# Sixteen products and minima of the first hyperbolic tile, moved from the attention block into the projection block

## The chip, the cores and the metric
One Trainium2 chip, all 8 of its cores. Each core takes one of 4 batches; the two cores of a batch run the same work up to the last stage, which each does for its half of the rows. The metric is the device time of the slowest core, in microseconds.

## The reference
A transformer layer on x of shape (4, 2048, 256). Attention with 16 heads of 16 columns: 6 ordinary heads, 4 hyperbolic ones, 6 with normalized queries and keys, all causal; then a soft mixture of 16 experts. What the change touches is the softmax of the hyperbolic heads:

```python
tq = jnp.sqrt(1.0 / curv + jnp.sum(q * q, axis=-1, keepdims=True))
tk = jnp.sqrt(1.0 / curv + jnp.sum(k * k, axis=-1, keepdims=True))
inner = jnp.einsum('bhtd,bhsd->bhts', q, k) - tq * jnp.swapaxes(tk, -1, -2)
arg = jnp.maximum(-curv * inner, 1.0 + 1e-07)
dis = jnp.sqrt(1.0 / curv) * jnp.arccosh(arg)
scores = 1.0 / (eps + dis) + _causal_bias(...)
return jnp.einsum('bhts,bhsd->bhtd', jax.nn.softmax(scores, axis=-1), v)
```

The softmax subtracts the largest score of each row. It belongs to the least `arg` of the row, and this least value over the allowed keys is what the moved products and minima find.

## The kernel before, in words
Three blocks follow each other, each with its own list of instructions for every engine, and a barrier between two of them.

**Projection** (`block_project`). 16 rows of tiles of 128 tokens, in 4 groups of 4. For each, x is normalized, turned (TensorE, L915), projected to q, k and v (L929, L932), rotated, scaled, and q and k are split into three bfloat16 parts (high and middle on ScalarE L815 and L820, low on VectorE L695). `turn_parts` transposes the parts, queries (L946) then keys (L951), in one PSUM bank each; VectorE copies the queries (L703; ScalarE does for every fourth, L833), ScalarE the keys (L827). The work is software-pipelined over six steps m: in step m group m is projected, group m - 1 is split, group m - 2 is turned. In steps 4 and 5 nothing is left to project, and TensorE only turns tiles 8 to 11 and 12 to 15. A turn waits for the copies of the one before, its bank being single.

SyncE's queue: `store_parts` writes a group's parts to DRAM when all its copies are made (4 DMAs, L418); after group 1's, in its step 3, it issues `load_first_queries` (9 DMAs, L399: queries 0 to 511 of the upper eight heads, stacked as 102 rows from the parts, on the semaphore `q_first[1]`); the keys for them (`k_loaded[0][1]`, L388) came a step earlier. The store of group 3 is the first thing of the attention block, followed by the keys of tile 1, 18 query loads for the second tiles (the normalized heads', then the hyperbolic heads'), and more keys and queries.

**Attention** (`block_attend`). A hand-made order of slots. Each slot s has one pair of heads of a plain tile: scores on TensorE (L1222, mask L1225) into one of two score banks, an exponential on ScalarE (L1373), and every second slot the value products (L1243). Between them stand tasks from `side_plan`, which go through two side banks in turn: "take" is a hyperbolic score (L1272), which VectorE reads with a maximum (L1778) into A, for GpSimd's squares (L1496) and ScalarE's root (table load L1393, square roots L1397); "chunk" is a product of 128 queries with up to 512 keys (L1260, mask L1264), of which VectorE takes a row minimum or maximum (L1766). The sixteen chunks of the hyperbolic tile 0 (4 heads by 4 rows of queries, 128, 256, 384 or 512 keys wide) have their place in slots 0 to 4: 6, 4, 2, 1 and 3 of them. Eight takes are in slots 0 to 3. The first root follows the exponential of slot 6. The minimum over all sixteen (L1770) starts a chain on GpSimd and ScalarE that ends in a transpose in slot 11 and a load of the largest scores.

The planner (`side_plan`) walks the slots; in each it places tasks of the tiles that are ready (the one due first), as much as its share of the time allows, and when no tile is ready it goes to the next slot and starts its account anew. The first hyperbolic tile is ready at slot 0, the second at slot 7 (`LOAD_SLOTS`), the two others' first tiles at slot 14. In slot 7 the first task is a chunk of the second hyperbolic tile; TensorE's list there is: scores of slot 8, this chunk; then in slot 8 the scores of slot 9.

```python
scores(0)
for s in range(SLOTS_ALL):
    some = (len(flow[s]) + 1) // 2
    if s + 1 < NSLOT:
        scores(s + 1)
    for task in flow[s][:some]:
        side_task(task)
```

**Experts** (`block_experts`). Not touched but for an unused semaphore.

Of the kernel before, what the change touches and what calls it, by code (L numbers as in the profile page):

```python
# [11 lines left out]
ALU = mybir.AluOpType  # L12
ACT = mybir.ActivationFunctionType
AX_X = mybir.AxisListType.X
# [176 lines left out]
def side_plan(passes, where):  # L191
# [41 lines left out]
    tiles = []  # L233
    for qt in range(NQT):
        for g in (HYP_G, STD_G, MIX_G):
            pairs = MAX_HEADS[g] // 2
            due = chain[qt] if g == HYP_G else plain_slot(g, qt, 0) - 1 - pairs - rows_later(qt)
            some = [("chunk", g, qt, j, c, h) for j in range(JB) for c in range(qt + 1) for h in range(MAX_HEADS[g])]
            if g != HYP_G:
                some += [("split", g, qt)] + [("rows", g, qt, hp) for hp in range(pairs)]  # L240
            tiles.append((due, g, q_at[qt, g] + LOAD_SLOTS if qt else FIRST_SLOT[g], some))
# [67 lines left out]
def build_places(nc, ctx, k):  # L309


    def sb(name, shape, dt=F32):
        return ctx.enter_context(nc.sbuf_tensor("k_" + name, shape, dt))

    def sem(name):
        return ctx.enter_context(nc.semaphore(name))

    KS = sb("KS", [P, NQT, H, QT], BF16)
    V = sb("V", [P, NG, NT, G * PW])


    cos_keys, mix_keys = (KS[:, NQT - 1, G * g:G * g + G, :].bitcast(F32) for g in (COS_G, MIX_G))
    cos_values, mix_values = (V[:, g, :, :].rearrange("p n w -> p (n w)") for g in (COS_G, MIX_G))
    QS = sb("QS", [P, QPLACES, G, QT], BF16)
    last_mix = query_plan(hyp_passes()[1])[0][NQT - 1, MIX_G]
    assert last_mix >= QPLACES // 2
    spare = QS[:, last_mix, :, :]
    return dict(k, KS=KS, QS=QS, V=V,

                Y=sb("Y", [P, NT, C]), scale=sb("scale", [P, 1]), second=sb("second", [P, 1]), neg_max=sb("neg_max", [P, NT]),  # L330
                wproj=cos_keys[:, 0:2, :], mu=cos_keys[:, 2:4, :],
                pb=mix_keys[:, 0, :], gamma=mix_keys[:, 1, :], beta=mix_keys[:, 2, :], slot_max=mix_keys[:, 3, :],
                turned=cos_values[:, 0:DUO * C].rearrange("p (u c t) -> p u c t", u=DUO, c=2),
                proj=cos_values[:, DUO * C:2 * DUO * C].rearrange("p (u c) -> p u c", u=DUO),
                rows=mix_values[:, 0:DUO * C].rearrange("p (u c) -> p u c", u=DUO),
                turned_x=mix_values[:, DUO * C:2 * DUO * C].rearrange("p (u c t) -> p u c t", u=DUO, c=2),
                pb3=spare[:, 0, 0:C], ones3=spare[:, 1, 0:P], small=spare[:, 2, :].bitcast(F32),
                out_stored=sem("out_stored"), front_loaded=sem("front_loaded"), mu_moved=sem("mu_moved"),
                k_loaded=[[sem(f"k_loaded{qt}_{half}") for half in range(2)] for qt in range(NQT)],
                q_first=[sem(f"q_first{half}") for half in range(2)],  # L340
                q_loaded=[sem(f"q_loaded{i}") for i in range(QPLACES)],
                parts_stored=[sem(f"parts_stored{i}") for i in range(2)])
# [62 lines left out]
FAC = 9  # L405


def turned_parts(k):


    return k["KS"][:, 1:3, :, :].rearrange("p i (q a) t -> p i q a t", q=2)
# [15 lines left out]
def block_project(nc, k, d, inputs):  # L427
# [4 lines left out]
    with ctx:  # L432
# [6 lines left out]
        def sem(name):  # L439
# [42 lines left out]
            sem, ["sc_done", "hi_done", "r_done", "mid_done", "lo_done", "aug_done", "tq_done", "tk_done",  # L482
                  "evq_done", "evk_done"])
        parts_stored = k["parts_stored"]
        ones_made, mu_step, mu_psum, mu_root = map(
            sem, ["ones_made", "mu_step", "mu_psum", "mu_root"])
        FILLED = 5 + N_HYP
        const_made, curv_loaded, inv_made = map(sem, ["const_made", "curv_loaded", "inv_made"])
        zero = sb("zero", [P, P])
# [5 lines left out]
        with nc.Block() as block:  # L495
# [30 lines left out]
            def _(pool):  # L526
# [62 lines left out]
                    g.tensor_scalar(F[:, :, 1, 12 + h], F[:, :, 1, 12 + h], k["curv"][:, h:h + 1], -1.0,  # L589
                                    ALU.mult, ALU.mult).then_inc(filled, 1)  # L590
                pool.wait_ge(filled, FILLED)
                g.memset(ones[:, :], 1.0).then_inc(ones_made, 1)
                for m in range(NGRP + 1):
                    now, old = m * U, (m - 1) * U
                    if m < NGRP:
# [18 lines left out]
            def _(dve):  # L614
# [83 lines left out]
                def evacuate(i):  # L698
                    m, u = group_of(i)
                    dve.wait_ge(tq_done, i + 1)  # L700
                    if m >= 2 and u == 0:
                        dve.wait_ge(parts_stored[m % 2], 16 * PART_DMAS * (m // 2))
                    v.tensor_copy(TS[0:2 * HW3, m % 2, 0, :, u * P:(u + 1) * P],  # L703
                                  tq_bank[0:2 * HW3, :].rearrange("p (a t) -> p a t", t=P)).then_inc(evq_done, 1)

                def mu_lengths(part):


# [18 lines left out]
                for m in range(NGRP + 2):  # L727
# [11 lines left out]
                        factors(m - 1)  # L739
                    if m >= 2:  # L740
                        evacuate(out)
                    if m < NGRP:
                        rotate(now + 1)
                    if mid:
# [1 line left out]
                            scaled(old + u)  # L746
                    if m >= 2:
                        evacuate(out + 1)
                    if m < NGRP:
                        rotate(now + 2)  # L750
                    if m + 2 < NGRP:
# [3 lines left out]
                        low(old + 1)  # L755
                    if m >= 2:
                        evacuate(out + 2)
                    if mid:
                        low(old + 2)
                    if m < NGRP:  # L760
                        rotate(now + 3)
                    if mid:
                        low(old + 3)

            @block.scalar
            def _(act):
# [139 lines left out]
            def _(pe):  # L906
# [29 lines left out]
                def turn_parts(i):  # L936
# [15 lines left out]
                                          k["identb"][:, :])  # L952
                    ins.then_inc(tk_done, 1)

                pe.wait_ge(const_made, 5)
                turn(0)
                turn(1)
                for m in range(NGRP + 2):
# [5 lines left out]
                        pe.wait_ge(mu_root, 1)  # L964
                    if m >= 2:
                        turn_parts(out)
                    if m < NGRP:
                        turn(now + 2)
                        project(now + 1)
                    if m >= 2:  # L970
                        turn_parts(out + 1)
                    if m < NGRP:
                        turn(now + 3)
                        project(now + 2)
                    if m >= 2:
                        turn_parts(out + 2)
                    if m + 1 < NGRP:
                        turn(now + U)
                    if m == 1:

                        pe.wait_ge(ones_made, 1)
                        pe.wait_ge(mu_step, 1)
                        for c in range(2):
                            ins = t.matmul(tk_bank[:, :].bitcast(F32)[:, 0:SLOTS], ones[:, :], mu_sq[:, c, :],
# [5 lines left out]
                        turn(now + U + 1)  # L990
                    if m >= 2:
                        turn_parts(out + 3)

# [8 lines left out]
def block_attend(nc, k, d):  # L1002
# [26 lines left out]
    with ctx:  # L1029
        def sb(name, shape, dt=F32):  # L1030
            return ctx.enter_context(nc.sbuf_tensor("b_" + name, shape, dt))
# [10 lines left out]
        M = sb("M", [P, G, QT])  # L1042
        OS = sb("OS", [P, 2, QT])
        RZ = sb("RZ", [P, 2, JB * G])
        mxp = sb("mxp", [P, JB * G, NQT])
        mrow = sb("mrow", [P, JB * G])
        mres = sb("mres", [P, JB * G])
        mparts = sb("mparts", [P, 2, JB * G, 3], BF16)
        mhyp = sb("mhyp", [P, NT, G])
        hw = sb("hw", [P, 2, JB, G])  # L1050

        MT = M[0:G * JB, 0, 0:P]

        KS, QS, V, Y = k["KS"], k["QS"], k["V"], k["Y"]


        turned, turned_x, proj, rows = k["turned"], k["turned_x"], k["proj"], k["rows"]
# [48 lines left out]
        with nc.Block() as block:  # L1106
# [553 lines left out]
            def _(dve):  # L1660
                v = nc.vector
                dve.sem_inc(os_ready, TWO)
                dve.sem_inc(side_free, TWO)

                for bank in obank:
                    v.memset(bank[:, :], 0.0).then_inc(banks_filled, 1)

# [155 lines left out]
def block_experts(nc, k, d):  # L1823
# [15 lines left out]
    with ctx:  # L1839
# [6 lines left out]
        def sem(name):  # L1846
# [58 lines left out]
            sem, ["x_loaded", "w_experts", "filled", "yt_psum", "yt_ready", "ao_psum", "l_psum", "xnt_psum",  # L1905
                  "xnt_ready"])
        (top_copied, logits_dve, logits_act, own_ready, own_first, own_max_ready, weights_summed, x2_own,
         pool_step, mean_ready, stats_done) = map(sem, ["top_copied", "logits_dve", "logits_act", "own_ready", "own_first",
                                        "own_max_ready", "weights_summed", "x2_own", "pool_step", "mean_ready",
                                        "stats_done"])  # L1910
# [687 lines left out]
```

## Time and profile before

| what | us |
|---|---|
| median of 3 runs (lowest, highest) | 837.15 (836.82, 852.79) |
| the profiled execution | 837.63 |
| its span on core 3, the slowest | 835.8 |
| its spans on the other cores | 825.3 to 834.5 |

The profiled execution took 1.8 us more than the span from the first to the last instruction of its slowest core. All times in the rows below are microseconds from the start of that span.

### The profile page before, as it was taken

The page shows a single profiled execution, that of the slowest core. Times are in us where ns is not written, and L with a number is a line of the kernel's source. Part 1 is how long each engine was busy: PE and PEld are TensorE (multiplying, and loading weights), DVE is VectorE, ACT ScalarE, POOL GpSimd, SP SyncE. Part 2 cuts the span into 40 slices and gives each one's busy share as a digit, 9 for nine tenths or more (in the row PEclk, how much of TensorE's full clock was granted, in tenths as well). Part 3 has the DMA queues.
Part 4 walks back from the last instruction along what each step waited for, and adds up shares of the span by engine and source line. Part 5 has one row for each costly group of instructions (what it writes and reads, how often), then busy time and mean ns, then how long its engine had stood idle before and what let it go on. Part 6 is the DMA issues. An engine that isn't in the chain of part 4 may idle for free. (4 is left out here: it accounts for less than half of the span.)

```text
span 835.8 us, 10588 instructions; the slowest of 8 cores (825.3 to 835.8 us)
## 1 busy us (share of the span) xinstructions
PE 649.2 (78%) x3632; PEld 265.7 (32%) x3632; DVE 519.0 (62%) x1035; ACT 686.7 (82%) x810; POOL 627.9 (75%) x529
## 2 busy tenths in 40 slices
PE   4968477888888788887788888878887767677785
PEld 2535342222222222222123222222233322223664
DVE  3887745576667776577567577576575633423784
ACT  3547655989999998999999899898999889977444
POOL 3646815579869678979857767978899999695785
PEclk9979667898789998599899799688699987989798
DMA  4003577585000002000000001020000000000701
GB/s 132 26 1 91 141 199 145 117 158 114 14 22 1 21 1 71 21 1 21 0 1 1 1 1 51 0 57 1 13 13 1 13 13 1 13 0 1 140 0 51
DMA packets 36227, 34.94 MB, mean 42 GB/s; under 512 B 7694, under 2 KB 35406, under 8 KB 35662
## 3 DMA queue, kind: packets, MB, share of 16 engines
q1 hardware_dynamic: 36174, 34.27, 17.2%
q8 instruction: 29, 0.48, 0.2%
q14 instruction: 24, 0.20, 0.1%
HBM read 26.23 MB, written 8.03 MB: 41 GB/s over the span
## 5 line engine op out<-in xcount | busy, mean ns | idle before, releaser
L1766 DVE TENSOR_REDUCE b_mxp<-b_side 128x1 f32<-128x512 f32 (+3 forms) x400 | 229.6, 607 | 129.0 <-PE b_side L1260 84.1
L1373 ACT ACTIVATE b_E<-b_score 128x1024 f32<-128x1024 f32 (+1 forms) x240 | 210.8, 894 | 34.3 <-PE b_score L1225 22.4
L1222 PE MATMUL b_score<-k_QS,k_KS 102*128 102x512 bf16 (+1 forms) x480 | 154.1, 394 | 70.9 <-ACT b_E L1373 67.2
L1496 POOL TENSOR_TENSOR b_EH<-b_A 128x1024 f32<-128x1024 f32 (+3 forms) x80 | 130.4, 1638 | 102.9 <-DVE b_A L1778 102.8
L1260 PE MATMUL b_side<-k_KS,k_QS 102*128 102x512 bf16 (+3 forms) x400 | 153.9, 407 | 47.8 <-DVE b_mxp L1766 29.0
L1512 POOL TENSOR_TENSOR b_A<-b_A,b_M 128x1024 f32<-128x1024 f32 (+3 forms) x80 | 161.1, 2030 | 22.8 <-ACT b_A L1420 12.0
L1502 POOL TENSOR_TENSOR b_A<-b_A,b_EH 128x1024 f32<-128x1024 f32 (+3 forms) x80 | 160.4, 2036 | 2.6 <-ACT b_EH L1397 2.5
L1243 PE MATMUL b_out<-b_E,k_V 128*17 128x512 f32 (+1 forms) x960 | 132.0, 626 | 0.4 <-ACT b_E L1373 0.4
L1778 DVE TENSOR_SCALAR b_A<-b_side 128x512 f32<-128x512 f32 (+1 forms) x160 | 95.6, 632 | 32.1 <-PE b_side L1272 30.8
L1260 PEld LDWEIGHTS b_side<-k_KS,k_QS 102*128 102x128 bf16 x400 | 40.1, 103 | 183.7 <-DVE b_mxp L1766 110.9
L1222 PEld LDWEIGHTS b_score<-k_QS,k_KS 102*128 102x128 bf16 x480 | 42.8, 105 | 161.8 <-ACT b_E L1373 118.1
L1410 ACT ACTIVATE b_A<-b_A,k_eps_dis,k_root 128x1024 f32<-128x1024 f32 (+1 forms) x80 | 87.8, 1150 | 0.0
L1404 ACT ACTIVATE b_A<-b_A 128x1024 f32<-128x1024 f32 (+3 forms) x80 | 70.9, 931 | 9.4 <-POOL b_A L1502 9.4
L1428 ACT ACTIVATE b_A<-b_A 128x2048 f32<-128x2048 f32 (+3 forms) x40 | 66.0, 1655 | 4.7 <-POOL b_A L1517 3.2
L1272 PE MATMUL b_side<-k_QS,k_KS 102*128 102x512 bf16 (+1 forms) x160 | 56.6, 384 | 9.2 <-DVE b_mxp L1766 2.4
L1397 ACT ACTIVATE b_EH<-b_EH,k_m_one 128x2048 f32<-128x2048 f32 (+1 forms) x32 | 60.6, 1941 | 0.2
L1225 PE MATMUL b_score<-k_neg_upb,k_identb 128*128 128x128 bf16 x192 | 43.4, 244 | 0.0
L1423 ACT ACTIVATE b_A<-b_A 128x4096 f32<-128x4096 f32 x12 | 43.4, 3615 | 0.0
L561 POOL TENSOR_TENSOR k_Y<-k_KS 128x256 f32<-128x256 f32 x16 | 18.2, 1140 | 30.1 <-DVE k_KS L649 30.1
L929 PE MATMUL a_qk<-i_w,a_xT 128*128 128x512 f32 x64 | 35.7, 687 | 3.6 <-ACT a_xT L787 3.5
L1243 PE MATMUL b_out<-b_A,k_V 128*17 128x512 f32 (+3 forms) x320 | 37.5, 543 | 0.7 <-ACT b_A L1428 0.7
L1272 PEld LDWEIGHTS b_side<-k_QS,k_KS 102*128 102x128 bf16 x160 | 15.8, 100 | 49.5 <-DVE b_A L1778 15.5
(285 smaller groups left out, 958.9 us busy)
## 6 DMA issues: line engine op xcount, KB each, us to landing
parts<-k_KS SPq DMA_DIRECT2D x8, 768.0 KB
k_QS<-parts SPq DMA_DIRECT2D x72, 64.0 KB
b_M<-m_dram SPq DMA_DIRECT2D x4, 1024.0 KB, 5.4
k_KS<-parts SPq DMA_DIRECT2D x8, 384.0 KB
i_X<-x SPq DMA_DIRECT2D x4, 512.0 KB, 5.3
k_KS<-parts SPq DMA_DIRECT2D x8, 256.0 KB
c_w<-w SPq DMA_DIRECT2D x4, 512.0 KB, 6.7
k_QS<-parts SPq DMA_DIRECT2D x12, 128.0 KB
```

Source lines behind the costliest of these rows:

```text
L1222: ins = t.matmul(score[half][:, x, c0:QT], keys(g, h, kb * P, P), stack[0:KROWS, h, c0:QT], start=True, stop=not masked)
L1243: ins = t.matmul(obank[hyp][32 * h:32 * h + PW, c0:QT], V[:, g, kb, PW * h:PW * h + PW], probs[:, h, c0:QT], start=(kb == 0), stop=(kb == ...
L1260: ins = t.matmul(out[:, 0:wide], queries(g, qt)[0:KROWS, h, j * P:(j + 1) * P], keys(g, h, c * QT, wide), start=True, stop=not diag)
L1272: ins = t.matmul(out[:, c0:QT], keys(HYP_G, h, kb * P, P), queries(HYP_G, qt)[0:KROWS, h, c0:QT], start=True, stop=True)
L1373: a.activation(E[:, n % 2, 2 * half:2 * half + 2, c0:QT], score[half][:, :, c0:QT], ACT.Exp).then_inc(e_ready, 1)
L1404: a.activation(x, x, ACT.Ln).then_inc(ln2_done, 1)
L1410: ins = a.activation(x, x, ACT.Ln, bias=k["eps_dis"][:, :], scale=k["root"][:, h:h + 1])
L1496: g_.tensor_tensor(hyp_tile(EH, n, half), x, x, ALU.mult).then_inc(sq_done, 1)
L1502: g_.tensor_tensor(x, x, hyp_tile(EH, n, half), ALU.add).then_inc(sum_pool, 1)
L1512: ins = g_.tensor_tensor(x, x, M[:, hh, c0:QT], ALU.subtract)
L1766: v.tensor_reduce(mxp[:, j * G + h, c:c + 1], src[:, 0:wide], AX_X, ALU.min if g == HYP_G else ALU.max).then_inc(side_free, 1)
L1778: v.tensor_scalar(A[:, u // 2 % 2, u % 2, h, c0:QT], src[:, c0:QT], ARG_MIN, None, ALU.max).then_inc(side_free, 1)
```

## The change
The planner leaves the first hyperbolic tile out. A function `chunk(i)` of TensorE and one of VectorE in the projection block make its sixteen products and minima, in steps 4 and 5, behind the turns: none behind turn 8, then 1, 1 and 2 behind turns 9, 10 and 11, and 3 behind each of turns 12 to 15. They use six PSUM banks of the projections, in turn. VectorE does each minimum behind its own query copy of that step (in step 4 ahead of the low parts that follow), and the minimum over all sixteen at the end of the block. The tiles `mxp` and `mhyp` now live through both blocks. The attention block counts its semaphore `least_done` up once at its start.

```diff
+            if (g, qt) == (HYP_G, 0):
+                continue
...
+CHUNKS_AT = (0, 1, 1, 2, 3, 3, 3, 3)
+def first_chunks(m, u):
+    at = U * (m - NGRP) + u
+    return range(sum(CHUNKS_AT[:at]), sum(CHUNKS_AT[:at + 1])) if m >= NGRP else range(0)
...
+        chunk_bank = xt_bank + qk_bank + v_bank
...
             @block.vector
+                def chunk(i):
+                    j, h = divmod(i, G)
+                    dve.wait_ge(chunk_psum, i + 1)
+                    v.tensor_reduce(k["mxp"][:, i, 0:1], chunk_bank[i % len(chunk_bank)][:, 0:(j + 1) * P], AX_X, ALU.min
+                                    ).then_inc(chunk_free, 1)
...
                     if mid:
                             scaled(old + u)
                     if m >= 2:
                         evacuate(out + 1)
+                    for i in first_chunks(m, 1):
+                        chunk(i)
...
                         low(old + 1)
                     if m >= 2:
                         evacuate(out + 2)
+                    for i in first_chunks(m, 2):
+                        chunk(i)
...
                     if mid:
                         low(old + 3)
+                    for i in first_chunks(m, 3):
+                        chunk(i)
+                dve.wait_ge(chunk_free, JB * G)
+                v.tensor_reduce(k["mhyp"][:, 0:JB, :].rearrange("p j h -> p (j h)"), k["mxp"][:, :, 0:1], AX_X, ALU.min)
...
             @block.tensor
+                def chunk(i):
+                    j, h = divmod(i, G)
+                    bank = chunk_bank[i % len(chunk_bank)]
+                    if i == 0:
+                        pe.wait_ge(k["k_loaded"][0][1], 16 * K_DMAS)
+                        pe.wait_ge(k["q_first"][1], 16 * Q_DMAS)
+                        pe.wait_ge(rot_done, NT)
+                        pe.wait_ge(sq_done, NT)
+                        pe.wait_ge(v_ready, NT)
+                    if i >= len(chunk_bank):
+                        pe.wait_ge(chunk_free, i - len(chunk_bank) + 1)
+                    wide = (j + 1) * P
+                    t.matmul(bank[:, 0:wide], k["QS"][0:KROWS, FIRST_PLACE[HYP_G], h, j * P:wide],
+                             k["KS"][0:KROWS, 0, G * HYP_G + h, 0:wide], start=True, stop=False)
+                    t.matmul(bank[:, j * P:wide], k["pos_upb"][:, :], k["identb"][:, :], start=False, stop=True
+                             ).then_inc(chunk_psum, 1)
...
                     if m >= 2:
                         turn_parts(out + 1)
+                    for i in first_chunks(m, 1):
+                        chunk(i)
...
                     if m >= 2:
                         turn_parts(out + 3)
+                    for i in first_chunks(m, 3):
+                        chunk(i)
...
+                dve.sem_inc(least_done, 1)
```

## Rows read from the trace of the kernel before

**Rows 1.** The page: busy us of each engine, its share of the span, instructions.
```profile
PE 649.2 (78%) x3632; PEld 265.7 (32%) x3632; DVE 519.0 (62%) x1035; ACT 686.7 (82%) x810; POOL 627.9 (75%) x529
```

**Rows 2.** Two stretches: us, busy of PE, PEld, DVE, ACT, POOL, clock, DMA share, GB/s.
```profile
117.40:136.90 19.50, 17.59 (x96) 6.46 (x96) 12.55 (x25) 5.22 (x7) 6.71 (x4) 0.65 0.76 184
...
200.00:300.00 100.00, 83.80 (x484) 24.67 (x483) 68.87 (x126) 96.88 (x93) 76.69 (x56) 0.91 0.06 20
```

**Rows 3.** Timeline of SyncE's queue: start, us of issuing, what.
```profile
94.70 4.73 SPq L418 DMA_DIRECT2D parts<-k_KS  x4
99.47 6.22 SPq L399 DMA_DIRECT2D k_QS<-parts  x9
107.87 12.88 SPq L418 DMA_DIRECT2D parts<-k_KS  x8
```

**Rows 4.** Half microseconds of core 3, columns as in rows 2.
```profile
106.50:107.00 0.50, 0.19 (x2) 0.00 (x1) 0.00 (x0) 0.50 (x2) 0.00 (x0) 0.50 0.64 88
107.00:107.50 0.50, 0.47 (x5) 0.50 (x6) 0.00 (x0) 0.50 (x1) 0.00 (x0) 0.50 0.35 43
...
108.00:108.50 0.50, 0.50 (x7) 0.50 (x7) 0.37 (x1) 0.00 (x0) 0.00 (x0) 0.50 0.23 55
...
109.00:109.50 0.50, 0.50 (x5) 0.50 (x6) 0.00 (x0) 0.50 (x1) 0.00 (x0) 0.50 0.96 270
```

**Rows 5.** Timeline of TensorE, the turns 10, 12 and 15.
```profile
100.18 1.06 PE L946 MATMUL a_tq<-k_identb,a_ST 128*102 128x128 bf16 x8 [1.09 <-DVE k_KS L703]
...
107.89 1.06 PE L951 MATMUL a_tk<-k_identb,a_ST 128*102 128x128 bf16 x8
...
114.00 0.65 PE L951 MATMUL a_tk<-k_identb,a_ST 128*102 128x128 bf16 x8 [0.66 <-ACT k_KS L827]
```

**Rows 6.** Timeline of VectorE, the last low part.
```profile
105.74 0.69 DVE L695 TENSOR_TENSOR a_ST<-a_QKS,a_ST 128x512 bf16<-128x512 f32 x1 [0.16 <-ACT a_ST L820]
```

**Rows 7.** Timeline of ScalarE, copies of keys 11 and 15.
```profile
106.78 1.02 ACT L827 COPY k_KS<-a_tk 102x1024 bf16<-102x1024 bf16 x1
...
114.75 1.03 ACT L827 COPY k_KS<-a_tk 102x1024 bf16<-102x1024 bf16 x1
```

**Rows 8.** Timelines of all engines in the opening of the attention block.
```profile
117.49 0.39 PE L1222 MATMUL b_score<-k_QS,k_KS 102*128 102x512 bf16 x1 [2.84 <-DVE b_out L1666]
...
122.84 0.15 PEld L1222 LDWEIGHTS b_score<-k_QS,k_KS 102*128 102x128 bf16 x1
...
123.70 0.26 PEld L1272 LDWEIGHTS b_side<-k_QS,k_KS 102*128 102x128 bf16 x2 [0.17 <-DVE b_mxp L1766]
...
129.09 1.91 PE L1243 MATMUL b_out<-b_E,k_V 128*17 128x512 f32 x8
...
136.93 1.28 ACT L1393 ACT_TABLE_LOAD   x1
...
137.59 0.38 PE L1260 MATMUL b_side<-k_KS,k_QS 102*128 102x512 bf16 x1
...
145.28 1.01 ACT L1373 ACTIVATE b_E<-b_score 128x1024 f32<-128x1024 f32 x1
```

**Rows 9.** VectorE's groups by form, 117 to 137 us: count, busy, mean ns, idle before.
```profile
L1778 DVE TENSOR_SCALAR b_A<-b_side 128x512 f32<-128x512 f32 x8 | 5.2, 686 | 3.9 <-PE b_side L1272 3.9
L1766 DVE TENSOR_REDUCE b_mxp<-b_side 128x1 f32<-128x512 f32 x4 | 2.6, 692 | 0.5 <-PE b_side L1264 0.5
L1766 DVE TENSOR_REDUCE b_mxp<-b_side 128x1 f32<-128x384 f32 x4 | 2.1, 556 | 1.7 <-PE b_side L1264 1.5
L1766 DVE TENSOR_REDUCE b_mxp<-b_side 128x1 f32<-128x256 f32 x4 | 1.7, 425 | 0.3 <-PE b_side L1264 0.2
L1766 DVE TENSOR_REDUCE b_mxp<-b_side 128x1 f32<-128x128 f32 x4 | 1.1, 290 | 0.6 <-PE b_side L1264 0.6
```

**Rows 10.** Timeline of SyncE's queue, loads of the second tiles' queries.
```profile
125.80 8.11 SPq L399 DMA_DIRECT2D k_QS<-parts  x18
```

More of the change, by code:

```diff
@@ L324, in build_places @@
     QS = sb("QS", [P, QPLACES, G, QT], BF16)
+    mxp, mhyp = sb("mxp", [P, JB * G, NQT]), sb("mhyp", [P, NT, G])
     last_mix = query_plan(hyp_passes()[1])[0][NQT - 1, MIX_G]
@@ L327, in build_places @@
     spare = QS[:, last_mix, :, :]
-    return dict(k, KS=KS, QS=QS, V=V,
+    return dict(k, KS=KS, QS=QS, V=V, mxp=mxp, mhyp=mhyp,
                 Y=sb("Y", [P, NT, C]), scale=sb("scale", [P, 1]), second=sb("second", [P, 1]), neg_max=sb("neg_max", [P, NT]),
@@ L484, in block_project @@
         parts_stored = k["parts_stored"]
-        ones_made, mu_step, mu_psum, mu_root = map(
-            sem, ["ones_made", "mu_step", "mu_psum", "mu_root"])
+        mu_step, mu_psum, mu_root = map(sem, ["mu_step", "mu_psum", "mu_root"])
+        chunk_psum, chunk_free = map(sem, ["chunk_psum", "chunk_free"])
+        chunk_bank = xt_bank + qk_bank + v_bank
         FILLED = 5 + N_HYP
@@ L591, in _ @@
                 pool.wait_ge(filled, FILLED)
-                g.memset(ones[:, :], 1.0).then_inc(ones_made, 1)
+                made(g.memset(ones[:, :], 1.0))
                 for m in range(NGRP + 1):
@@ L741, in _ @@
                         evacuate(out)
+                    for i in first_chunks(m, 0):
+                        chunk(i)
                     if m < NGRP:
@@ L966, in _ @@
                         turn_parts(out)
+                    for i in first_chunks(m, 0):
+                        chunk(i)
                     if m < NGRP:
@@ L971, in _ @@
                         turn_parts(out + 1)
+                    for i in first_chunks(m, 1):
+                        chunk(i)
                     if m < NGRP:
@@ L976, in _ @@
                         turn_parts(out + 2)
+                    for i in first_chunks(m, 2):
+                        chunk(i)
                     if m + 1 < NGRP:
@@ L979, in _ @@
                     if m == 1:
-                        pe.wait_ge(ones_made, 1)
+                        pe.wait_ge(const_made, 6)
                         pe.wait_ge(mu_step, 1)
@@ L992, in _ @@
                         turn_parts(out + 3)
+                    for i in first_chunks(m, 3):
+                        chunk(i)
 NTILE = NG * NQT
@@ L1044, in block_attend @@
         RZ = sb("RZ", [P, 2, JB * G])
-        mxp = sb("mxp", [P, JB * G, NQT])
         mrow = sb("mrow", [P, JB * G])
@@ L1048, in block_attend @@
         mparts = sb("mparts", [P, 2, JB * G, 3], BF16)
-        mhyp = sb("mhyp", [P, NT, G])
         hw = sb("hw", [P, 2, JB, G])
@@ L1054, in block_attend @@
         KS, QS, V, Y = k["KS"], k["QS"], k["V"], k["Y"]
+        mxp, mhyp = k["mxp"], k["mhyp"]
         turned, turned_x, proj, rows = k["turned"], k["turned_x"], k["proj"], k["rows"]
@@ L1907, in block_experts @@
         (top_copied, logits_dve, logits_act, own_ready, own_first, own_max_ready, weights_summed, x2_own,
-         pool_step, mean_ready, stats_done) = map(sem, ["top_copied", "logits_dve", "logits_act", "own_ready", "own_first",
-                                        "own_max_ready", "weights_summed", "x2_own", "pool_step", "mean_ready",
-                                        "stats_done"])
+         pool_step, mean_ready) = map(sem, ["top_copied", "logits_dve", "logits_act", "own_ready", "own_first",
+                                        "own_max_ready", "weights_summed", "x2_own", "pool_step", "mean_ready"])
         (step_done, var_ready, log_ready, rstd_ready, xs_ready, xn_ready, len_ready, len_inverse, scale_ready) = map(
```

## The prediction
> **What bounds the kernel now.** I read the page's busy times first, then a split of the span into long stretches, and then the timelines of each engine around the change. The page shows the reader that ScalarE is the busiest engine [rows 1]. In the stretches this becomes sharper: from 200 to 300 us ScalarE works 96.9 of 100 us, but from 117.4 to 136.9 us, the opening of the attention block, only 5.2 of 19.5 [rows 2]. So a shift of ScalarE's work in the opening should stay to the end, while ScalarE's own load there costs nothing. In that opening TensorE is busy 17.6 us at a mean clock of 0.65 (mostly the lower of its two levels, 1.2 GHz), VectorE 12.6 us. What the opening produces is the first root of ScalarE: its table load at 136.93 [rows 8].
>
> The other end of the change is the close of the projection block. The SyncE timeline shows what happens there: the turned parts of group 1 are stored from 94.70, the nine loads of the first queries that the new products read are issued from 99.47 to 105.69, and the store of group 2 is issued at 107.87 [rows 3].
>
> **What is removed.** Sixteen products, sixteen masks and sixteen minima go from slots 0 to 4 of the attention block. VectorE loses 2.6 + 2.1 + 1.7 + 1.1 = 7.5 us of minima [rows 9]. The planner places nothing else there: with the tile gone no tile is ready before slot 7 (the next hyperbolic one has its queries from slot 7 on), and from slot 7 the plan is computed from the same remaining tiles, so every later slot keeps its tasks; 16 tasks fewer keep the parity of the two side banks.
>
> What is left on TensorE up to the scores of slot 6, from the starts in the timeline at the lower clock: a slot's two scores with masks take 0.86 us at 384 columns (122.84 to 123.70), so about 1.06, 1.06, 0.86, 0.86, 0.64, 0.64 and 0.43 for slots 0 to 6, together 5.5; eight takes of the hyperbolic scores at about 0.42 are 3.4; the value products of two key blocks 1.91 and about 1.2 [rows 8]. The sum is 12 us after 117.49, so 129.5 (there GpSimd's and VectorE's parts are done: its eight takes of 0.69 us, [rows 9], are 5.2), and the table load then comes at about 130.2 instead of 136.93: a gain of 6.7 us. If the clock rose in the middle of the opening, as it does at its end, about 3 us less would be needed: a gain of 9.7.
>
> A second limit stops the gain short. SyncE issues 18 query loads for the second tiles of queries from 125.80 to 133.91 [rows 10], and the first product that needs them, at 137.59 [rows 8], is queued on TensorE ahead of the scores of slot 9. They have therefore landed by 137.6 and not before 133.9; I take 137.2, the end, since the next product starts almost there and the queue is full. These loads hang on the start of the attention block, whose gain does not move them. From 137.2 one product (0.6) and the scores of slot 9 (1.0) lead to an exponential of ScalarE at 139.0, which now starts at 145.28 [rows 8]. So the opening can give 6.2 to 6.3 us relative to the block's start, even if its own work shrinks by 9.7. Were the loads down at 133.9, the full 9.7 could be had. I take 6.3.
>
> **What is added, and where.** The first product is put behind the turn of the tenth part (number 9, counting from 0) and ahead of number 10. It waits for the keys, for the first queries and for the last projections. Number 10's turn now starts at 100.18 [rows 5]; the queries have not been fully issued until 105.69. When do they land? In half microseconds the share of the DMA engines falls from 0.64 (from 106.5) over 0.35 (107.0) to 0.23 (108.0), and is up at 0.96 at 109.0 with the packets of the next store [rows 4]. So the last of these loads lands between 107.5 and 109.5. I take 108.5: the tail reaches into the time of the store, but the store itself will be issued later and not be in its way. Behind the waiting product stand on TensorE all six remaining turns; behind its minimum on VectorE stand the low parts of group 3; behind the turns, ScalarE's copies and, in the end, SyncE's store.
>
> Step by step from 108.5, with 0.4 for a product and its mask, 1.94 for the two halves of a turn at the lower clock, 0.6 for a low part or a query copy of VectorE [rows 6] and 0.9 to 1.0 for a copy of ScalarE [rows 7]:
> - product 0 until 108.9, turn 10 until 110.9; ScalarE copies its keys until 112.0, makes the two middle parts left (1.1) until 113.1, copies queries 11 until 114.1 and keys 11 until 115.0. Turn 11, product 1, and products 2 and 3 lie beside this.
> - turn 12's second half can start at 115.1; it starts at 107.89 now [rows 5]. That is 7.2 later. The rest of the stall of 8.7 is absorbed, since middle and low parts that came late before are ready.
> - from there VectorE has the longest queue: the minima 4 to 6 (1.15), copy (0.6), 7 to 9 (1.3), copy (0.6), 10 to 12 (1.5) and 13 to 15 (1.9), at 0.29, 0.42, 0.56 and 0.69 each by width [rows 9] less some 0.1 of overlap, begun at about 116.0 when product 4 is there, then 0.3 for the last minimum over all sixteen. It ends at 123.4; ScalarE's last copy, now until 115.78 [rows 7], would end at 122.3.
>
> The block ends at 123.4 instead of 115.78, 7.6 later; with some ten semaphore hops not counted I take **8.0** late. With the landing at 107.5 or 109.5 it is 7 or 9.
>
> **Sum.** Late by 8.0, gained 6.3: **+1.7 us**. By ScalarE's own arrival (8.0 - 6.7) it would be +1.3, so both limits agree. From 145 us on everything stands as now relative to that exponential, with the DMAs for the largest scores needed only later. The profiled execution took 837.6 us, 835.8 of it the span; 837.6 + 1.7 = 839.3, and it lies 0.5 above the median of the runs shown, 837.15. I forecast **839.0 us**, no change that can be told: 2% (16.7 us) is about what a measurement of this kernel can tell from none.
>
> A page of the Trainium skill speaks the other way. Perfetto Trace Analysis, Optimization Strategy, says that where the most contended engine changes between regimes, interleaving the regimes may improve the time. The trace shows two such regimes here (VectorE and TensorE against ScalarE's idle opening; a closing projection block with gaps), so by that rule the moved work would be nearly free and the first rival below would be the likely one. I give it less, because the row of the query loads [rows 3] puts the data behind the place.
>
> **Rivals.**
> 1. The moved work fits the gaps (not slower). If the queries were down when TensorE arrives, only products 2 and 3 and the closing minima would count: about 1.0 + 0.5 = 1.5 late, against 6.3 gained: 837.6 - 4.8 = 832.8. For it: VectorE and ScalarE wait in the closing turns. Against it: issue until 105.69, arrival at about 99. A half way to it: a landing at 107.5 with loads for the second tiles down earlier, 7 - 9.7 = -2.7, 834.9.
> 2. TensorE stays at its lower clock in the closing turns (slower). After about 8 us of idleness all sixteen products and twelve half turns run at 0.5. Then every turn from 12 on costs 1.94 plus 1.0 to 1.6 of products, and TensorE replaces VectorE as the bound: from the end of turn 12 at 116.1, three turns are 5.8 and the four groups of products 1.0 + 1.2 + 1.4 + 1.6, so 127.1, and the last minima end at 128.1: 12.3 late. It decides where the clock rises later than about turn 13. For it: the clock is 0.50 here in the row at 109.0 [rows 4]. Against it: in the kernel before it rises by 114, where the last half turn takes 0.65 instead of 1.06 [rows 5], with TensorE no more densely used than it would be from 108.5 on. Time: 837.6 + 12.3 - 6.3 = 843.6. The Trainium skill, TensorE: Matmul & The Clock Gate, Why this matters for your kernels, advises against idle gaps between bursts, as the engine falls back to the lower clock; here it would only keep it there.
> 3. The shift is lost in slack later on. ScalarE still idles 3.1 us from 200 to 300 [rows 2], so all of the 1.7 may vanish: 837.6.
>
> **How the numbers follow.** Forecast with its bounds (7 to 9 late, 6.3 gained, rival 3 included: 837 to 841) 0.55; rival 1 with its half way 0.2; rival 2, in part or whole, 0.2; others 0.05. Without the outer half of rivals 1 and 2 the range is 833.5 to 845.5. Faster by over 2% would need 16.7 us, more than ScalarE's whole idle time in the opening, 14.3 us [rows 2]: 0.01. Slower by over 2% needs both rival 2 and a further wait: 0.03. Within: 0.96.
>
> **What would show it.** In the changed profile: a gap of TensorE of 8 to 9 us ahead of the first product, ended by a DMA; turn 10 at about 109; the first score of the attention block at 125 to 126 instead of 117.49; from there to the table load 10 to 13 us instead of 19.4; the first product of slot 7 as late as the block's start; a wait of ScalarE ahead of the exponential of slot 9; no minima in slots 0 to 4. It is wrong if turn 10 starts before 105, if the first score comes later than 130, or if the table load keeps its distance from the first score.

## The result, and the profile after

The changed kernel took 841.88 us (median of 6 runs, 840.18 to 843.91) beside 837.7 for the one before (median of 6). The ratio is 1.0038, with a 95% interval of 1.0020 to 1.0057: 3.2 us slower, clear of zero and far inside 2%. The two medians lie 4.2 us apart, the two profiled executions 3.7 (841.32 beside 837.63). The forecast was 839.0, +1.7 on the profiled execution, with a range from 833.5 to 845.5. Core 7 is the slowest of the profiled execution. On cores 0 to 3 this execution had a mean granted clock of 0.76 to 0.81 from 160 to 180 us, where the kernel before had 0.91 to 1.00, and three of these cores lose 1.8 to 2.9 us there.

```profile
span 839.5 us, 10590 instructions; the slowest of 8 cores (829.4 to 839.5 us)
PE 645.5 (77%) x3632; PEld 265.3 (32%) x3632; DVE 515.8 (61%) x1035; ACT 687.4 (82%) x810; POOL 626.8 (75%) x529
```

The page alone says nothing: each engine is busy within 4 us of [rows 1]. The timelines do. TensorE on core 7 of the changed kernel (start, duration, what, and in brackets the idle time ahead):

```profile
96.92 1.06 PE L975 MATMUL a_tq<-k_identb,a_ST 128*102 128x128 bf16 x8 [1.40 <-DVE k_KS L716]
97.78 1.06 PE L980 MATMUL a_tk<-k_identb,a_ST 128*102 128x128 bf16 x8
109.51 0.27 PE L998 MATMUL a_xt<-k_KS,k_QS 102*128 102x128 bf16 x1 [10.67 <-issue]
...
109.74 1.06 PE L975 MATMUL a_tq<-k_identb,a_ST 128*102 128x128 bf16 x8
...
115.69 1.06 PE L980 MATMUL a_tk<-k_identb,a_ST 128*102 128x128 bf16 x8
...
126.65 0.61 PE L1277 MATMUL b_score<-k_QS,k_KS 102*128 102x512 bf16 x1 [3.40 <-DVE b_out L1722]
```

Behind turn 9 TensorE stands still for 10.67 us. The view names "issue" and not a DMA as what it waited for; the next two views point at the query loads, and the experiments settle it. Turn 10, which started at 100.18 before, comes at 109.74, turn 12's second half at 115.69 instead of 107.89 [rows 5]. SyncE's queue and the DMA engines on the same core:

```profile
99.22 6.21 SPq L402 DMA_DIRECT2D k_QS<-parts  x9
115.68 14.07 SPq L430 DMA_DIRECT2D parts<-k_KS  x8
129.79 5.04 SPq L391 DMA_DIRECT2D k_KS<-parts  x6
134.88 8.10 SPq L402 DMA_DIRECT2D k_QS<-parts  x18
```
```profile
106.00:107.00 1.00, 0.00 (x0) 0.00 (x0) 0.00 (x0) 0.00 (x0) 0.00 (x0) 0.50 0.72 90
107.00:108.00 1.00, 0.00 (x0) 0.00 (x0) 0.00 (x0) 0.00 (x0) 0.00 (x0) 0.50 0.28 57
108.00:109.00 1.00, 0.00 (x0) 0.00 (x0) 0.00 (x0) 0.00 (x0) 0.00 (x0) 0.50 0.09 29
109.00:110.00 1.00, 0.49 (x5) 0.42 (x6) 0.08 (x1) 0.00 (x0) 0.00 (x0) 0.50 0.00 0
```

The windows (columns as in [rows 2]) show that no engine works while the last packets of the query loads pass; it is so from 104 us on, and product 0 starts at 109.51. The tail is long although no store stands in its way: the store of group 2, at 107.87 in [rows 3], is issued at 115.68. VectorE's end of the block:

```profile
109.92 0.29 DVE L722 TENSOR_REDUCE k_mxp<-a_xt 128x1 f32<-128x128 f32 x1 [10.14 <-PE a_xt L1000]
...
123.34 1.28 DVE L722 TENSOR_REDUCE k_mxp<-a_qk 128x1 f32<-128x512 f32 x2
124.66 0.18 DVE L792 TENSOR_REDUCE k_mhyp<-k_mxp 128x16 f32<-128x16 f32 x1
```

VectorE now ends the block at 124.84, a microsecond behind ScalarE's last copy. Then ScalarE in the opening of the attention block, to be laid beside [rows 8]:

```profile
125.17 1.28 ACT L1399 ACT_TABLE_LOAD   x1 [1.37 <-PEq L508]
...
136.85 1.28 ACT L1448 ACT_TABLE_LOAD   x1
...
145.82 1.02 ACT L1428 ACTIVATE b_E<-b_score 128x1024 f32<-128x1024 f32 x1 [0.52 <-PE b_score L1277]
147.84 1.03 ACT L1428 ACTIVATE b_E<-b_score 128x1024 f32<-128x1024 f32 x1 [0.99 <-PE b_score L1277]
```

(PEq is the sequencer of TensorE, which takes part in the barrier.) From the opening table load to the first root's it is 11.7 us, where the profile before has 20.8 on core 3 and 21.0 on core 7. The granted clock rises in the middle of this opening, at about 131.9 us, 6.7 us behind the opening table load. The kernel before stayed at the lower level until about 131.5 on core 3, 15.4 us behind its own. The changed kernel, columns as in [rows 2]:

```profile
130.00:131.00 1.00, 1.00 (x6) 0.55 (x5) 0.72 (x2) 0.25 (x2) 0.20 (x1) 0.50 0.86 259
131.00:132.00 1.00, 1.00 (x6) 0.46 (x5) 0.86 (x2) 0.59 (x1) 1.00 (x1) 0.55 0.65 201
132.00:133.00 1.00, 1.00 (x11) 0.22 (x9) 0.96 (x2) 0.75 (x1) 1.00 (x2) 1.00 0.86 183
```

Behind the first root the waits of the changed kernel from 100 to 165 us (in all, times, longest) name what is new, and TensorE's timeline has the two of them on the query loads:

```profile
PE b_score L1277 <- DMA k_QS<-parts: 5.1, 1, 5.1
...
POOL b_A L1567 <- DMA b_M<-m_dram: 3.5, 1, 3.5
...
PE b_side L1315 <- DMA k_QS<-parts: 1.1, 1, 1.1
```
```profile
142.22 1.01 PE L1277 MATMUL b_score<-k_QS,k_KS 102*128 102x512 bf16 x2 [5.07 <-DMA k_QS<-parts]
144.34 0.59 PE L1315 MATMUL b_side<-k_KS,k_QS 102*128 102x512 bf16 x1 [1.12 <-DMA k_QS<-parts]
```

The first and third are the second tiles' queries, which TensorE wants for slot 8's scores and slot 7's product; only the part that reaches ScalarE costs time (0.52 and 0.99 above, where 0 and 0.24 stood, at slots 9 and 10). GpSimd's wait for the largest scores shows on core 7 alone.

The cores start their work up to 4 us apart and not in the same order in two executions, so all kernels below are compared from one point, the start of turn 8's query half, up to which none of them differs in the order of TensorE's work. (From turn 9 the two even kernels would look 1.4 us better than they are: two of their products stand between turns 8 and 9, and turn 9 starts 4.7 us behind turn 8 instead of 3.3.) This table has the mean over the eight cores of the profiled execution, in us later (+) or earlier (-) than in the kernel before. "Block" is the first table load of the attention block, right behind the barrier, "root 1" the table load of the first root, "root 2" the next such load (the third pair's, at slot 29; the second pair's root needs none).

| kernel | block | root 1 | root 2 | root 2 less block | time beside before |
|---|---|---|---|---|---|
| the change | +9.5 | +0.1 | +2.8 | -6.7 | 1.0038 (1.0020 to 1.0057) |
| products late | +3.9 | -5.3 | -3.3 | -7.1 | 0.9975 (0.9953 to 0.9998) |
| queries early | +1.5 | -8.0 | -6.3 | -7.8 | 0.9950 (0.9916 to 0.9984) |
| wait alone | +7.8 | -1.8 | +0.4 | -7.4 | 1.0032 (1.0012 to 1.0051) |
| left out | -0.1 | -9.6 | -7.7 | -7.6 | 0.9947 (0.9923 to 0.9971) |
| largest first | +1.4 | -8.1 | +2.6 | +1.2 | 1.0049 (1.0028 to 1.0069) |
| second queries early | +7.7 | -1.7 | -2.2 | -9.8 | 0.9988 (0.9965 to 1.0011) |
| both | +7.5 | -1.8 | +7.7 | +0.2 | 1.0115 (1.0075 to 1.0155) |
| both, even | +10.1 | +0.7 | +9.6 | -0.6 | 1.0134 (1.0103 to 1.0164) |
| one tile early | +1.5 | -7.7 | -7.2 | -8.8 | 0.9920 (0.9884 to 0.9956) |
| even | +3.2 | -6.7 | -3.4 | -6.6 | 0.9987 (0.9952 to 1.0022) |

The differences are taken ahead of rounding. Of the change's +2.8 at root 2, cores 4 to 7 alone show +1.8.

### The profile page after: what moved, and what is told of

It reads as the page before. It is cut to its first block and busy times, and to the rows that moved or that the text cites. A ratio compares the mean times of both kernels' runs of the same rounds, so it can differ in the third digit from the quotient of the medians.

```text
span 839.5 us, 10590 instructions; the slowest of 8 cores (829.4 to 839.5 us)
## 1 busy us (share of the span) xinstructions
PE 645.5 (77%) x3632; PEld 265.3 (32%) x3632; DVE 515.8 (61%) x1035; ACT 687.4 (82%) x810; POOL 626.8 (75%) x529
## 5 line engine op out<-in xcount | busy, mean ns | idle before, releaser
L1822 DVE TENSOR_REDUCE k_mxp<-b_side 128x1 f32<-128x512 f32 (+3 forms) x384 | 221.8, 612 | 130.6 <-PE b_side L1315 85.8
L1315 PE MATMUL b_side<-k_KS,k_QS 102*128 102x512 bf16 (+3 forms) x384 | 148.5, 408 | 47.4 <-DVE k_mxp L1822 28.8
L1298 PE MATMUL b_out<-b_E,k_V 128*17 128x512 f32 (+1 forms) x960 | 131.5, 623 | 0.4 <-ACT b_E L1428 0.4
```

The source lines that it names most:

```text
L1298: ins = t.matmul(obank[hyp][32 * h:32 * h + PW, c0:QT], V[:, g, kb, PW * h:PW * h + PW], probs[:, h, c0:QT], start=(kb == 0), stop=(kb == ...
L1315: ins = t.matmul(out[:, 0:wide], queries(g, qt)[0:KROWS, h, j * P:(j + 1) * P], keys(g, h, c * QT, wide), start=True, stop=not diag)
L1822: v.tensor_reduce(mxp[:, j * G + h, c:c + 1], src[:, 0:wide], AX_X, ALU.min if g == HYP_G else ALU.max).then_inc(side_free, 1)
```

## The experiments

**Is it the wait, or the work?** Four kernels, each a small edit of the changed one. The first puts the products behind the last four turns, where the queries should have landed:

```diff
-CHUNKS_AT = (0, 1, 1, 2, 3, 3, 3, 3)
+CHUNKS_AT = (0, 0, 0, 0, 4, 4, 4, 4)
```

> The changed kernel with its sixteen products behind turns 12 to 15 alone, four behind each, so that the queries have landed (107.5 to 109.5 us) before TensorE comes to the first one (about 107.5). Theory A, the time is lost in the wait of the first product and all that stands behind it: the projection block ends 2 to 4 us late instead of 9 to 10, the opening of the attention block keeps its gain of 6 to 9, and the kernel is 3 to 6 us faster than the one before (832 to 835). Theory B, the time is lost to the added work itself, whose VectorE minima lengthen the closing turns wherever they stand: the block ends 8 or more late, and the kernel stays at 2 to 5 us slower than before (840 to 843).

The second leaves the products and moves the loads, from SyncE's step 3 to its step 2:

```diff
-                    if m == 3:
-                        load_first_queries(sp, k, d, 1)
                     if m == 2:
...
                         load_keys(sp, k, d, 0, 1)
+                        load_first_queries(sp, k, d, 1)
```

> The changed kernel with the nine loads of the first queries issued one step earlier, right behind the loads of the first keys (at about 88 instead of 99 us); the products stay where the change has them. Theory A (the wait): no gap of TensorE ahead of the first product, the block ends 2 to 4 us late, the kernel is 3 to 6 us faster than before (832 to 835). Theory B (the work): as slow as the changed kernel, 840 to 843.

The third and the fourth leave the products and minima out; the third keeps the wait.

```diff
-CHUNKS_AT = (0, 1, 1, 2, 3, 3, 3, 3)
+CHUNKS_AT = (0,) * 8
...
-                dve.wait_ge(chunk_free, JB * G)
+                v.memset(k["mxp"][:, :, 0:1], 2.0).then_inc(chunk_free, 1)
+                dve.wait_ge(chunk_free, 1)
...
                         turn_parts(out + 1)
+                    if m == NGRP:
+                        pe.wait_ge(k["k_loaded"][0][1], 16 * K_DMAS)
+                        pe.wait_ge(k["q_first"][1], 16 * Q_DMAS)
```

> The changed kernel without its sixteen products and minima (the least distances of the first tile are a constant 2.0), but with TensorE's wait for the keys and the first queries left at their place. Theory A: the wait alone gives most of the delay; the block ends 6 to 8 us late, and the kernel is within 838 to 841. Theory B: the wait alone is cheap, since the turns behind it have slack; the block ends at most 3 late, and the kernel is at 831 to 834.

> The changed kernel without its sixteen products and minima (a constant 2.0 in their place) and without the wait: the projection block as before, the opening of the attention block without the moved work. It measures what the removal can give at most. Both theories: the block ends within 1 us of before. If the second tiles' query loads are the floor of the opening (the prediction's second limit, 6.3 us), the kernel is 5 to 7 us faster than before (830.5 to 832.5). If the opening's own work sets it, 8 to 10 faster (827.5 to 829.5). Less than 4 would say that a later wait takes the gain.

Measured beside 836.2 of the kernel before on that chip: 834.3 with the products late, 830.66 with the queries early, 838.81 with the wait alone, 831.2 with all left out. Theory A, the wait, holds in all of them, with two sizes off: products late gains 2.1 us by its ratio where 3 to 6 were expected, and with the queries early the block is only 1.5 late where 2 to 4 were expected. The wait alone puts the block 7.8 - (-0.1) = 7.9 us later; with the queries early the same sixteen products and minima put it only 1.5 - (-0.1) = 1.6 later. Their sum is the 9.5 of the change. So the wait is shown twice, once by keeping it without the work and once by keeping the work without it. In the kernel with the wait alone the view names the DMA, on core 3:

```profile
109.77 1.06 PE L976 MATMUL a_tq<-k_identb,a_ST 128*102 128x128 bf16 x8 [10.77 <-DMA k_QS<-parts]
...
111.72 1.01 ACT L857 COPY k_KS<-a_tk 102x1024 bf16<-102x1024 bf16 x1 [9.24 <-PE a_tk L981]
```

TensorE's gap is that of the changed kernel, and ScalarE stands behind it for 9.24 us with its next copy. With the queries early, core 7 has no gap; product 0 follows turn 9 (here at 97.10) within 0.1 us:

```profile
97.10 1.06 PE L974 MATMUL a_tq<-k_identb,a_ST 128*102 128x128 bf16 x8 [0.87 <-DVE k_KS L715]
97.96 1.06 PE L979 MATMUL a_tk<-k_identb,a_ST 128*102 128x128 bf16 x8
98.81 0.31 PE L997 MATMUL a_xt<-k_KS,k_QS 102*128 102x128 bf16 x1
```

Products late costs 3.9 - 1.5 = 2.4 more than queries early. A part of it is still the wait: on all eight cores TensorE stands 0.7 to 1.4 us (1.1 in the mean) ahead of its first product, and this starts 12.2 to 13.2 us behind turn 9, as in the changed kernel (12.6 to 13.2). Core 7:

```profile
110.07 0.22 PE L998 MATMUL a_xt<-k_KS,k_QS 102*128 102x128 bf16 x1 [1.27 <-issue]
```

The rest may be the four products and minima behind each of the last turns; no run takes it apart from the clock. On cores 0 and 7, where the first products and masks take 0.22 us each as here, the block is 1.8 and 2.6 late; on the others, where a mask takes 0.31, it is 3.7 to 4.7. The granted clock at that point is 1.00 on core 0 and 0.50 on core 2. The kernel with everything left out is at -7.7 at root 2 and gains 0.53% (4.4 us) in all, so what the removal gave was short of its 9.6 at root 1 in every variant: 1.7 to 2.7 us are lost between the roots, whatever stands ahead. That was below the 5 to 7 expected, and the second question. Another 3.3 us (7.7 at root 2, 4.4 in all) are lost late: from root 2 to the ninth table load of a root the kernel with everything left out stays 7.1 to 8.2 us ahead in the mean, and at the later ones it is 5.0 to 6.0. No run looks for the cause of that part.

**Where do 2 us go between the roots?** The next kernels start from queries early. One moves the lower heads' first loads behind the largest scores:

```diff
-                load_keys(sp, k, d, 0, 0)
-                load_first_queries(sp, k, d, 0)
                 store_largest(0)
                 load_largest(0)
+                load_keys(sp, k, d, 0, 0)
+                load_first_queries(sp, k, d, 0)
```

> The version with the first queries loaded a step earlier, and besides the load of the lower heads' keys and first queries (15 DMAs, 1.3 MB) put behind the store and load of the largest scores. All versions with the moved work lose 1.7 to 2.7 us between the first and the second root of ScalarE. Theory C: they lose it since the round trip of the largest scores runs through the traffic of these loads (4.6 us from store to load in the changed kernel, 2.6 before); then GpSimd's wait for the largest scores (2.8 to 3.5 us where it shows) goes, and the kernel gains 1 to 2 us against the version without the swap (827.5 to 830 where that was 830.7). Theory D: they lose it in slots 8 and 9, waiting for the second tiles' queries; then nothing changes here.

The other issues the second tiles' query loads ahead of the barrier:

```diff
                         store_parts(sp, k, d, old)
+                    if m == NGRP:
+                        sp.wait_ge(parts_stored[1], 16 * PART_DMAS)
+                        place = query_plan(hyp_passes()[1])[0]
+                        for g in (COS_G, HYP_G):
+                            p = place[1, g]
+                            load_queries(sp, k, d, 1, slice(G * g, G * g + G), slice(p, p + 1), k["q_loaded"][p])
...
-                load_later_queries(1, COS_G)
-                load_later_queries(1, HYP_G)
```

> The version with the first queries loaded a step earlier, and besides the 18 loads of the second tiles' queries issued in the projection block, right behind the store of group 2, instead of behind the barrier. Theory D: TensorE's waits for them (5 to 7 us ahead of the scores of slot 8, about 1 ahead of slot 7's product) go, and the kernel gains 1 to 2 us against the version without (828.5 to 830). Theory C: these waits lie beside ScalarE's root and cost nothing; the time stays at 830 to 831.5.

> Both moves of loads together. If theories C and D each hold a part, the second root comes 9 us earlier than in the kernel before instead of 6.3, and the kernel is at 827 to 829 beside 836.2 of before. If only one holds, it is as fast as that one alone.

> Both moves, and the sixteen products spread evenly, two behind each of the eight turns. With three behind the last turns the block ended 1.5 us late, behind VectorE's last minima. If that tail is what the products cost, two instead of three save about 0.6 us, and the block ends 0.5 to 1 us late; if the minima in the middle delay the low parts as much, it stays at 1.5.

Beside 836.49 of the kernel before: 841.63, 835.89, 847.15 and 848.76. No expectation of a time was met. Largest first was meant to save 1 to 2 us and lost 8.9 at root 2 beside queries early (+2.6 and -6.3). Core 2 shows where, 42 us behind its first root. This is the wait of ScalarE for the scores of slot 24; SyncE's queue of the same core stands below it, with the same loads of the version without the swap last:

```profile
176.41 1.02 ACT L1427 ACTIVATE b_E<-b_score 128x1024 f32<-128x1024 f32 x1 [7.67 <-PE b_score L1276]
```
```profile
142.53 0.32 SPq L1180 DMA_DIRECT2D m_dram<-b_M  x1
145.37 0.34 SPq L1187 DMA_DIRECT2D b_M<-m_dram  x1
145.76 2.88 SPq L391 DMA_DIRECT2D k_KS<-parts  x6
148.68 3.89 SPq L402 DMA_DIRECT2D k_QS<-parts  x9
152.62 10.57 SPq L391 DMA_DIRECT2D k_KS<-parts  x12
```
```profile
146.38 0.35 SPq L1187 DMA_DIRECT2D b_M<-m_dram  x1
146.77 5.36 SPq L391 DMA_DIRECT2D k_KS<-parts  x12
```

The 15 loads moved behind the largest scores push the twelve loads of further keys from 146.77 to 152.62, and these end at 163.19 instead of 152.13. Slot 24 is the first of the third row of tiles. By the code it waits for the last six of these twelve keys and for the nine loads of its queries, which come right behind them (from 163.23 instead of 152.17); which of the two lands last no run shows. Up to 168 us ScalarE runs as in the version without the swap. That answers Theory C for this stretch: in the mean the version with the swap is 6.2 ahead of the kernel before at slot 10 and 6.1 at slot 23, the one without 6.0 and 6.4. GpSimd's wait for the largest scores shows on one core instead of three, and nothing was gained by it. The cure cost 8 us at slot 24.

Second queries early shows the effect it was made for and pays for it in another place. The table says so: root 2 less block is -9.8 instead of -7.8, 2.1 us won, and the block comes at +7.7 instead of +1.5. Core 2:

```profile
110.01 11.11 SPq L402 DMA_DIRECT2D k_QS<-parts  x18
121.90 3.73 SPq L430 DMA_DIRECT2D parts<-k_KS  x4
```
```profile
113.64 1.02 ACT L861 COPY k_KS<-a_tk 102x1024 bf16<-102x1024 bf16 x1
121.97 1.28 ACT L1402 ACT_TABLE_LOAD   x1 [7.32 <-PEq L508]
```

SyncE issues until 121.12; the barrier waits for SyncE too, and ScalarE stands 7.32 us although its last copy was done at 114.66. The kernel with both moves has both losses (+7.5 at the block, 9.5 between the roots), and the even one has them as well, with the block at +10.1.

**One tile early.** Nine of the eighteen loads fit into another gap of SyncE's queue, between the stores of groups 1 and 2:

```diff
                         store_parts(sp, k, d, old)
+                    if m == NGRP - 1:
+                        sp.wait_ge(parts_stored[1], 16 * PART_DMAS)
+                        p = query_plan(hyp_passes()[1])[0][1, COS_G]
+                        load_queries(sp, k, d, 1, slice(G * COS_G, G * COS_G + G), slice(p, p + 1), k["q_loaded"][p])
...
-                load_later_queries(1, COS_G)
```

> The version with the first queries a step earlier, and besides nine of the eighteen loads of the second tiles' queries (the normalized heads') issued in step 3 of the projection block, behind the store of group 1, where SyncE's queue has 8 us to spare before the store of group 2. With all eighteen behind the store of group 2 the barrier waited 6 us for SyncE, but the 1.7 us between the first and the second table load of the roots were saved. Theory D': the nine cost the barrier nothing, and let the hyperbolic queries land 4 us earlier: the block still ends 1 to 2 us late, the second table load comes 7.5 to 8.5 us earlier than before instead of 6.3, and the kernel is at 0.992 to 0.994 of the one before instead of 0.995. Theory C': the projection block's stores are delayed by the loads, and what is won behind the barrier is lost ahead of it: 0.995 to 0.998.

> The version with the first queries a step earlier, its sixteen products spread evenly, two behind each of the eight turns, instead of 0, 1, 1, 2, 3, 3, 3, 3. If the 1.5 us by which the block still ends late are the tail of VectorE's last minima, the block ends 0.5 to 1 us late. If the minima ahead of the low parts push those (and the turns behind them) as far, it ends 1.5 or more late. Either way within 1 us of the version with three (0.994 to 0.997 of the kernel before).

Beside 838.35 of the kernel before: 830.77 with one tile early, ratio 0.9920, and 837.27 for the even spread. Theory D' holds, with root 2 at -7.2 a little short of the 7.5 to 8.5 expected: the block stays at +1.5, root 2 less block goes from -7.8 to -8.8, and the ratio is the lowest measured here, 0.8% below the kernel before. Its interval overlaps those of queries early and of left out, so that it is faster than these rests on the table loads. SyncE's queue on core 4, the nine loads in the gap:

```profile
93.90 3.82 SPq L430 DMA_DIRECT2D parts<-k_KS  x4
103.23 3.69 SPq L402 DMA_DIRECT2D k_QS<-parts  x9
107.08 12.80 SPq L430 DMA_DIRECT2D parts<-k_KS  x8
119.92 5.90 SPq L391 DMA_DIRECT2D k_KS<-parts  x6
```

Where the time between the roots goes shows when ScalarE's exponentials are compared in the same way (mean over the cores, us beside the kernel before):

| kernel | root 1 | slot 8 | slot 9 | slot 10 | slot 24 |
|---|---|---|---|---|---|
| the change | +0.1 | +0.5 | +1.3 | +2.0 | +2.8 |
| left out | -9.6 | -9.2 | -8.4 | -7.6 | -7.7 |
| queries early | -8.0 | -7.6 | -6.8 | -6.0 | -6.3 |
| largest first | -8.1 | -7.5 | -7.0 | -6.2 | +1.9 |
| one tile early | -7.7 | -7.7 | -7.6 | -7.5 | -7.2 |
| second queries early | -1.7 | -1.7 | -1.7 | -1.7 | -2.2 |

Some 2 us go in slots 8 to 10, where TensorE has waited for the second tiles' queries. With half of these loads issued early 0.2 are left, with all of them nothing. That is Theory D.

The even spread was meant to shorten the tail. Its block comes at +3.2, not at 0.5 to 1, so the second expectation of the two was right. 1.4 us of it arise behind turn 8: there VectorE stands 1.17 us on core 5 for the first two products and makes their minima ahead of the scaled rows, and turn 9 starts that much later. By the ratios the kernel is also 0.4% slower than queries early (the intervals overlap), where at most 1 us was expected, and loses 3.3 us between the roots instead of 1.7. Part of that is a longer wait for the second tiles' queries (ScalarE waits 2.94 us ahead of one exponential on core 1), but why the spread of the products should cause it stays open.

## Why the prediction was right, point by point

The time, the sign and the places are those of the forecast. Two of its terms were off by 1.5 and 1.9 us in opposite directions, so that the sum came out nearer than its parts; that is luck.

- *The wait of the first product.* Right in place and mechanism. The landing was mis-sized: I took 108.5 with 109.5 as the late bound, and TensorE starts product 0 at 109.51 behind a turn 9 at 96.92. The kernel before has turn 9 at 97.17 on core 3, so this is 109.8 on the time scale of [rows 5], and 110.0 in the mean of the eight cores. I expected the tail of the loads to be shorter without the store beside it; it is not. The gap of TensorE is 10.7 us where 8 to 9 were forecast.
- *The block 8.0 late.* Measured 9.5, above the bound of 9. The wait alone gives 7.9 of it and the products and minima 1.6. The late landing makes 1.3 of the 1.5 that I missed. That VectorE's minima end the block, behind ScalarE, was right: by 1.0 us, where the sum had 1.1.
- *The gain stopped by the second tiles' queries at 6.3 although the opening itself gives 6.7 to 9.7.* The opening gives 9.4 (9.5 - 0.1), near the upper bound: the clock does rise in its middle. The floor is real, since loading those queries earlier raises what is left at root 2 from 7.8 with the first queries early to 8.8 and 9.8. Its size was wrong: the forecast puts 6.3 at the exponential of slot 9, and measured there it is 8.2 (9.5 - 1.3). The queries land sooner than I took: slot 7's product starts 19.7 us behind the opening table load (19.1 to 21.2 on the eight cores), where the forecast has 21.1 (137.2 - 116.1). It is also not the first to wait: the scores of slot 8, which stand ahead of it in TensorE's list, wait 5.07 us for the other half of the same loads.
- *The sum.* 8.0 - 6.3 = +1.7 was forecast at the exponential of slot 9; it is 9.5 - 8.2 = +1.3 there, 9.5 - 6.7 = +2.8 at root 2 (+1.8 on cores 4 to 7), and 3.2 by the ratio of the times.
- *Nothing lost behind the exponential of slot 9.* Not so. 0.7 us more are lost at slot 10 by the same query loads. Behind that, cores 0 to 2 lose another 1.8 to 2.9 while they have the lower clock named above, and core 7 loses 1.1, where GpSimd waits 3.5 us for the largest scores, which the prediction left aside.
- *Rival 1 (the moved work fits the gaps, 832.8).* It became true once the queries were loaded early: block at +1.5, which is its term to a tenth, and 4.2 us faster (0.9950 of 837.7 is 833.5), where 4.8 were priced. The Trainium skill, Perfetto Trace Analysis, Optimization Strategy, says that interleaving regimes may improve the time. The runs agree for the version with the queries early (0.9950) and not for the change as it was made (1.0038): here the data's arrival decides.
- *Rival 2 (lower clock in all closing turns).* Not so. On core 7 the turns up to 13's first half ran at the lower level, and then it rose, at about 118.2. In the kernel before it rose at about 111.2 on core 3, in turn 14:

```profile
117.00:118.00 1.00, 1.00 (x10) 0.87 (x9) 0.90 (x3) 0.80 (x1) 0.00 (x0) 0.50 0.96 252
118.00:119.00 1.00, 1.00 (x17) 0.98 (x16) 0.68 (x2) 0.04 (x1) 0.00 (x0) 0.88 1.00 293
```

- *Rival 3 (lost in slack).* Not so: in the means over the cores the 2.8 of root 2 has become 3.4 to 5.2 at every later table load. Why it grows is not shown.

## What to carry to other kernels

Work moved into a gap of an engine brings its data's deadline with it: look up when the loads that it reads are issued and landed, and move these first. Here the same sixteen products cost 9.5 us ahead of their data and 1.6 behind it. And an issuing queue is a resource ahead of a barrier: eighteen loads that cost some 2 us behind the barrier cost 6 us in front of it, while nine of them in a gap of the same queue cost nothing there and gained 1. And a point from which kernels are compared has to lie ahead of all that differs.

## What the runs showed of the hardware that I had not expected

The last packets of nine loads (0.8 MB) take long to land while no engine of the core works: on core 7 they are issued by 105.4, the DMA engines' share is 0.28 from 107 and 0.09 from 108, and the engine that waits goes on only at 109.5, 4.1 us behind the last issue (4.1 to 4.9 on the eight cores). And eighteen issues by SyncE that take 8.1 us behind the barrier took 9.7 to 11.4 us on the eight cores in front of it, right behind the store of a group; whether the store is the reason was not tried.
